# Layer 0's self product from a host-turned x in plain fp32, y kept in PSUM, and layer norm statistics taken off GpSimd

### What is the reference?

```python
def _L0_gnn_ref(h, edge_index, W_self, b_self, W_neigh, b_neigh, ln_gamma, ln_beta):
    src, dst = edge_index
    msg = h[dst] @ W_neigh.T + b_neigh
    neigh = segment_sum(msg, src) / maximum(degree(src), 1.0)[:, None]
    out = relu(h @ W_self.T + b_self + neigh)
    x = h + out
    mean = jnp.mean(x, axis=-1, keepdims=True)
    var = jnp.mean(jnp.square(x - mean), axis=-1, keepdims=True)
    return (x - mean) * jax.lax.rsqrt(var + LN_EPS) * ln_gamma + ln_beta     # inner norm

x = _layernorm(x + _L0_gnn_ref(x, ...))                                      # outer norm
x = _layernorm(x + _L1_gnn_ref(x, ...))    # relu(x @ self_w.T + agg @ neigh_w.T + biases)
x = _layernorm(x + _L2_gnn_ref(x, ...))    # weighted segment sum, then one product
x = _layernorm(x + _L3_gnn_ref(x, ...))    # attention over the edges
```

### What was edited?

The host also hands in x turned, one [128, 4, 128] block for each tile of nodes. In layer 0's node phase the transposes, the split and the twelve fp32r matmuls of a tile are replaced by four plain fp32 matmuls of that block with the whole, unsplit self weight. The product has four PSUM banks in place of two, and y and the centred y are written back into the bank. The means and the outer shift move from GpSimd to VectorE; the sum of squares reads the plain sum, with a scale of -D. The lags of layer 0's stages on ScalarE, VectorE, GpSimd and TensorE are shortened; in `sync`, the line `in_steps(sp, NT, [(0, load_next), (3, load_weights), (11 if inner else 7, store)])` stays as it is.

```diff
-            first_weights = WeightSplit(ph, [(w_neigh0, 0), (w_self0, 1)])
+            first_weights = WeightSplit(ph, [(w_neigh0, 0)])
+                sp.dma_start(w_self_whole[:], w_self0.rearrange("(c p) n -> p c n", p=P)).then_inc(whole_weight_in, 16)
...
             def squares(act, t):
-                act.wait_ge(norm.mean.sem, norm.mean.upto(t))
-                nc.scalar.activation(junk[:, t.half, :], y[:, t.slot, :], ACT.Square, bias=column(t, NEG_MEAN),
+                act.wait_ge(y_ready.sem, y_ready.upto(t))
+                nc.scalar.activation(junk[:, t.half, :], y(t), ACT.Square, bias=column(t, SUM), scale=-float(D),
                                      accum_out=column(t, SQUARES)).then_inc(norm.squares.sem, 1)
...
             if inner:
+                xt = sb("xt", [P, UNROLL, DC, P], F32, ph)
+                product_bank = [pb(f"pp_n{layer}{k}", [P, D], F32, ph) for k in range(UNROLL)]
...
             def load(sp, t):
+                if inner:
+                    if t.has(UNROLL):
+                        sp.wait_ge(node_product_done.sem, node_product_done.upto(t, UNROLL))
+                    sp.dma_start(xt[:, t.slot], x_turned[bass.ds(t.times(1), 1), :, :, :]
+                                 .rearrange("o p c n -> p (o c) n")).then_inc(xt_landed.sem(t), 16)
                 if t.has(UNROLL):
                     sp.wait_ge(y_done.sem, y_done.upto(t, UNROLL))
...
                 if inner:                                    # gpsimd
-                    in_steps(pool, NT, [(0, fetch), (2, add_beta), (3, norm1("mean", pool)),
-                                        (6, norm2("mean", pool)), (8, norm2("shift", pool))])
+                    in_steps(pool, NT, [(0, pick), (1, fetch), (2, add_beta)])
...
                 if inner:                                    # scalar
-                    stages = [(9, norm2("apply", act)), (0, high), (4, norm1("squares", act)),
-                              (7, norm2("squares", act)), (4, norm1("std", act)), (7, norm2("std", act))]
+                    stages = [(4, norm2("apply", act)), (1, norm1("squares", act)), (2, norm2("squares", act)),
+                              (1, norm1("std", act)), (2, norm2("std", act))]
...
                 def center(t):
                     dve.wait_ge(norm_inner.mean.sem, norm_inner.mean.upto(t))
-                    if t.has(2):
-                        dve.wait_ge(y2_done.sem, y2_done.upto(t, 2))
-                    nc.vector.scalar_tensor_tensor(centered[:, t.half, :], y[:, t.slot, :],
-                                                   stats[:, t.slot, NEG_MEAN:NEG_MEAN + 1],
-                                                   gamma_beta[:, 0, :],
-                                                   ALU.add, ALU.mult).then_inc(scaled_gamma.sem, 1)
+                    dve.wait_ge(norm_inner.squares.sem, norm_inner.squares.upto(t))
+                    nc.vector.scalar_tensor_tensor(bank(t), bank(t), stats[:, t.slot, NEG_MEAN:NEG_MEAN + 1],
+                                                   gamma_beta[:, 0, :], ALU.add, ALU.mult).then_inc(scaled_gamma.sem, 1)
...
                 if inner:                                    # vector
-                    stages = [(2, preact), (8, norm2("rstd", dve)), (0, low), (5, norm1("rstd", dve)),
-                              (2, residual), (4, center), (5, outer)]
+                    stages = [(1, preact), (2, norm1("rstd", dve)), (1, residual), (2, center), (1, norm1("mean", dve)),
+                              (2, outer), (3, norm2("rstd", dve)), (3, norm2("shift", dve))]
...
+                def whole_product(t):
+                    pe.wait_ge(xt_landed.sem(t), xt_landed.landed(t))
+                    if t.has(UNROLL):
+                        pe.wait_ge(y2_done.sem, y2_done.upto(t, UNROLL))
+                    for c in range(DC):
+                        last = nc.tensor.matmul(bank(t), xt[:, t.slot, c, :], w_self_whole[:, c, :],
+                                                start=c == 0, stop=c == DC - 1)
+                    last.then_inc(node_product_done.sem, 1)
```

More of the change, by code:

```diff
@@ L100, in in_steps, with build @@
     straight(range(last * UNROLL, n + deepest))
-def build(nc, x, src, dst, edge_weight, w_self0, b_self0, w_neigh0, b_neigh0, gamma, beta,
+def build(nc, x, x_turned, src, dst, edge_weight, w_self0, b_self0, w_neigh0, b_neigh0, gamma, beta,
           w_self1, b_self1, w_neigh1, b_neigh1, w_neigh2, w_qkv, out):
@@ L159, in build @@
         var_term = sb("var_term", [P, 3], F32)
-        mean_factor = sb("mean_factor", [P, 1], F32)
         last_scale = sb("last_scale", [P, NT], F32)
@@ L164, in build @@
         w_lo = [sb(f"w_lo{k}", [P, DC, D], F32R) for k in range(3)]
+        first_layer = ctx.enter_context(ExitStack())
+        w_self_whole = sb("w_self_whole", [P, DC, D], F32, first_layer)
         pool_steps = sem("pool_steps")
         rows_in = sem("rows_in")
+        whole_weight_in = sem("whole_weight_in")
         weight_landed = sem("weight_landed")
@@ L394, in _ @@
                 nc.vector.memset(ones_row[:], 1.0)
-                nc.vector.memset(mean_factor[:], -1.0 / D)
                 for k, (_, term) in enumerate(NESTED_VARIANCE):
@@ L578, in build @@
         x_landed = slots("x_landed")
+        xt_landed = slots("xt_landed")
         preact_done = Count(sem("preact_done"))
@@ L594, in __init__, with close @@
                 self.applied = Count(sem(f"{name}_applied"))
-            def close(self, n, counts=None):
-                for count in counts or (self.mean, self.squares, self.std, self.rstd, self.scale, self.applied):
+            def close(self, n):
+                for count in (self.squares, self.std, self.rstd, self.scale, self.applied):
                     count.close(n)
@@ L613, in column, with mean @@
                 return stats[:, t.slot, k:k + w]
-            def mean(eng, t):
-                eng.wait_ge(y_ready.sem, y_ready.upto(t))
-                eng.tensor_tensor(column(t, NEG_MEAN), column(t, SUM), mean_factor[:], ALU.mult)\
+            def mean(dve, t):
+                dve.wait_ge(y_ready.sem, y_ready.upto(t))
+                nc.vector.tensor_scalar(column(t, NEG_MEAN), column(t, SUM), -1.0 / D, None, ALU.mult)\
                     .then_inc(norm.mean.sem, 1)
             def squares(act, t):
-                act.wait_ge(norm.mean.sem, norm.mean.upto(t))
-                nc.scalar.activation(junk[:, t.half, :], y[:, t.slot, :], ACT.Square, bias=column(t, NEG_MEAN),
+                act.wait_ge(y_ready.sem, y_ready.upto(t))
+                nc.scalar.activation(junk[:, t.half, :], y(t), ACT.Square, bias=column(t, SUM), scale=-float(D),
                                      accum_out=column(t, SQUARES)).then_inc(norm.squares.sem, 1)
@@ L629, in std @@
                     last = nc.scalar.activation(column(t, STD + k), column(t, SQUARES), ACT.Sqrt,
-                                                bias=var_term[:, k:k + 1], scale=factor / D)
+                                                bias=var_term[:, k:k + 1], scale=factor / float(D) ** 3)
                 last.then_inc(norm.std.sem, 1)
@@ L635, in rstd, with shift @@
                 nc.vector.reciprocal(column(t, RSTD, width), column(t, STD, width)).then_inc(norm.rstd.sem, 1)
[L637 to L644, removed]
+            def shift(dve, t):
+                dve.wait_ge(norm.rstd.sem, norm.rstd.upto(t))
+                nc.vector.tensor_scalar(column(t, SHIFT, width), column(t, RSTD, width), column(t, SUM), -1.0 / D,
+                                        ALU.mult, ALU.mult).then_inc(norm.scale.sem, 1)
             def apply(act, t):
@@ L648, in apply @@
                 target_free(act, t)
-                nc.scalar.activation(target(t), y[:, t.slot, :], ACT.Identity, bias=column(t, SHIFT),
+                nc.scalar.activation(target(t), y(t), ACT.Identity, bias=column(t, SHIFT),
                                      scale=column(t, RSTD)).then_inc(norm.applied.sem, 1)
@@ L724, in rows_free @@
                         act.wait_ge(rows_scattered.sem(t), rows_scattered.landed(t, 1))
-                norm = norm_steps(norm_outer, y, y_done, stats, junk, lambda t: rows[:, t.slot, :], rows_free)
+                norm = norm_steps(norm_outer, lambda t: y[:, t.slot, :], y_done, stats, junk,
+                                  lambda t: rows[:, t.slot, :], rows_free)
                 pick_last, scatter = scatter_steps(norm_outer, cur_last, rows, y_dram)
@@ L870, in vector @@
                                        (7, norm("rstd", dve)), (5, residual), (7, norm("shift", dve)),
-                                       (2, low), (5, norm("mean", dve)), (1, run_sums),
+                                       (2, low), (1, run_sums),
                                        (7, weights.early(weights.low_chunk, dve))])
@@ L931, in node_programs @@
             cur = sb(f"cur_n{layer}", [P, UNROLL], I32, ph)
```

(99 more changed lines are left out.)

### Where does the old version spend its time?

The page is one execution under the profiler, slowest core; times in us unless marked ns, Lnnn a source line. Parts: engine busy times, 40 slices in busy tenths (PEclk is TensorE's granted clock), DMA queues, the critical chain, the costliest instruction groups (busy, mean ns, idle before and its releaser), DMA issues. The chain is left out here.

```text
span 1772.1 us, 30537 instructions
## 1 busy us (share of the span) xinstructions
PE 1464.6 (83%) x6654; PEld 1109.9 (63%) x6654; DVE 1317.9 (74%) x3397; ACT 895.8 (51%) x2091; POOL 969.1 (55%) x1440
## 2 busy tenths in 40 slices
PE   2759997878787659999999949994999999299993
PEld 1348875555555448878788837663788887266661
DVE  8969868878788858867777748884455555979994
ACT  2312126666666631138788857774333333246664
POOL 2743328888888733325555547885433330047775
PEclk9769999999999969999999979997999999599996
DMA  2046544555555445449999965564687774023332
GB/s 107 2 149 198 164 135 141 168 170 167 171 170 171 139 166 183 163 157 321 316 314 327 309 244 169 181 186 155 219 248 238 246 240 143 0 67 110 108 115 79
DMA packets 143605, 312.54 MB, mean 176 GB/s; under 512 B 20145, under 2 KB 25305, under 8 KB 143301
## 3 DMA queue, kind: packets, MB, share of 16 engines
q1 hardware_dynamic: 100836, 181.02, 30.2%
q0 software_dynamic: 42720, 130.99, 24.6%
HBM read 192.88 MB, written 123.98 MB: 179 GB/s over the span
## 5 line engine op out<-in xcount | busy, mean ns | idle before, releaser
L692 PE MATMUL pp_n<-w_hi,x_hi 128*128 128x512 f32 x632 | 263.1, 416 | 42.6 <-DVE y L1087 39.1
L692 PE MATMUL pp_n<-w_hi,x_lo 128*128 128x512 f32 x632 | 249.5, 395 | 0.0
L692 PE MATMUL pp_n<-w_lo,x_hi 128*128 128x512 f32 x632 | 249.4, 395 | 0.0
L666 POOL DMA_INDIRECT g<-neigh_rows,cur_n x158 | 157.5, 997 | 130.0 <-POOL cur_n L657 125.6
L692 PE MATMUL pp_e<-w_hi,edge_hi 128*128 128x512 f32 x480 | 201.9, 421 | 7.9 <-DVE y L858 7.5
L692 PE MATMUL pp_e<-w_hi,edge_lo 128*128 128x512 f32 x480 | 191.2, 398 | 0.0
L692 PE MATMUL pp_e<-w_lo,edge_hi 128*128 128x512 f32 x480 | 191.2, 398 | 0.0
L796 ACT ACTIVATE edge_hi<-sums 128x512 fp32r<-128x512 f32 x120 | 75.3, 628 | 225.1 <-DVE sums L829 224.9
L829 DVE TENSOR_TENSOR_SCAN sums<-same_run,sums,pt_e 128x128 f32<-128x128 f32 (+1 forms) x468 | 185.5, 457 | 1.9 <-PE pt_e L888 0.2
L692 PEld LDWEIGHTS pp_n<-w_hi,x_hi 128*128 128x128 f32 x632 | 118.7, 188 | 80.2 <-DVE x_lo L1066 40.5
L1066 DVE TENSOR_TENSOR x_lo<-pt_n,x_hi 128x512 fp32r<-128x512 f32 x158 | 108.6, 688 | 66.6 <-ACT x_hi L1041 66.6
(11 more groups left out here) (208 smaller groups left out, 4130.8 us busy)
## 6 DMA issues: line engine op xcount, KB each, us to landing
values<-done SPq DMA_DIRECT2D x234, 256.0 KB, 4.2
neigh_rows<-rows SPq DMA_DIRECT2D x80, 256.0 KB, 2.0
x<-in_x SPq DMA_DIRECT2D x78, 256.0 KB, 2.9
x<-values SPq DMA_DIRECT2D x78, 256.0 KB, 4.1
pair<-values SPq DMA_DIRECT2D x39, 512.0 KB, 5.1
out_x<-pair SPq DMA_DIRECT2D x39, 512.0 KB, 3.9
w_stage<-in_L_gnn_W SPq DMA_DIRECT2D x3, 1024.0 KB, 5.5
node_row<-sorted_src_row SPq DMA_DIRECT2D x40, 64.5 KB, 3.1
```

What stands on the lines that cost most here:

```text
L666: nc.gpsimd.indirect_dma_start(to[:, t.slot, :], None, x_dram, bass.IndirectOffsetOnAxis(ap=cur[:, t.slot:t.slot + 1], axis=0))\
L692: last = nc.tensor.matmul(bank, a[:, c, :], w[slot][:, c, w_cols], start=(c == 0 and a is hi and w is w_hi), stop=(c == DC - 1 and a is lo))
```

### How fast was the old version?

| what | before |
|---|---|
| median of three runs | 1775.0 us |
| span of the profiled execution | 1772.1 us |
| TensorE matmul busy | 1464.6 us (83%) |
| VectorE busy | 1317.9 us (74%) |
| GpSimd busy | 969.1 us (55%) |
| ScalarE busy | 895.8 us (51%) |
| layer 0's node phase, 246 to 640 us: PE, DVE, ACT, POOL busy | 291.2, 302.3, 247.6, 305.4 us |
| the same stretch: granted TensorE clock, DMA rate | 0.97, 161 GB/s |

### What did the forecast say?

The prediction took a loop through the finished tile's store slot to bound layer 0's node phase at 7.2 us a tile. The phase takes 530 us for 366, so 1775 + 164 - 9 is 1930 us, range 1885 to 1970.

### Did it help?

New time over old: 1.0807, so slower.

The changed kernel takes 1919.11 us (median of 4 runs, 1916.88 to 1920.57) against 1775.71 us before. The ratio is 1.0807, with a 95% interval of 1.0791 to 1.0822: 143 us slower.

The account below looks back on a forecast made before the run.

Parts of the forecast that it names:

- A tile every 7.2 us from the loop: Layer 0's node phase: activation waits for the store four tiles back, its root gates the next residual; 7.2 us a tile.
- The loop was to bind for 68 tiles: Layer 0's node phase: binds from about tile 7 to 75, until SyncE has no loads left; 68 x 7.2 = 490 us.
- The phase was forecast at 530 us against 366: Layer 0's node phase: 490 us of loop plus 40 for 11 tiles at 3.6, in place of 79 x 4.63.
- The shorter lags were to give back 9 us at the end: End of layer 0's node phase: the shorter lags save about 9 us.
- Without the loop 3.6 us a tile and 1685 us in all: Strongest opposing case, layer 0: activation finds its slot free, about 3.6 us a tile, kernel 1685 us; chance of faster 0.08.
- five passes over a tile: Layer 0's node phase: VectorE keeps five passes, each near 0.67 us, so work alone allows about 3.6 us a tile.
- The other forecast, 4 us a tile for fp32 matmuls and 1715 us: Variant of the loop-free case: plain fp32 matmuls fill 4 us, making 1715 us in place of 1685; no separate chance.
- The other layers were to stay: Layers other than 0: they lose only a tiny mean and stay as they are.
- VectorE's chain, fed by ScalarE's high part: Layer 0's node phase before the change: claimed as the limit at 4.63 us a tile.
- Rivals that the runs put aside: Layer 0, named for the experiments: TensorE's four fp32 matmuls at a falling clock; shortened lags with y in PSUM; no chances given.

### Why was the prediction right?

1930 us was forecast and 1919.1 measured, 143 us above the kernel before. The mechanism forecast was the one that the runs show. The cause of the 143 us is the store, not the arithmetic. The change moved ScalarE's last activation from nine steps behind to four, and left the store eleven steps behind, in one SyncE program with the loads. An activation needs the slot that the store of four tiles earlier leaves. SyncE reaches that store only after its wait for the newest residual, and the next residual needs a root that ScalarE works out behind that activation. So a closed path runs through every single tile, 6.95 us long on average where a tile took 4.63 before, and ScalarE stands idle for 4.4 us of each turn until a store has landed. With the store moved four steps earlier, to lag 7, and all else as changed, the kernel took 1686.2 us in place of 1919.1: this one number is worth 233 us.

Point by point:

- A tile every 7.2 us from the loop was forecast; the turn in the timeline takes 7.02, the mean of all 68 is 6.95. The terms were SyncE's 0.8 us from the residual's end to the store's issue (measured 0.82), 2.9 for the landing (unchanged at 2.9; 3.01 to the activation's start), 2.52 for the activation, two squares and the root (2.40 from the activation's start to the reciprocal's), 0.3 for the reciprocal and semaphores (0.09 from the reciprocal's start to the residual's) and the residual's 0.67 (0.70).
- The loop was to bind for 68 tiles, from about tile 7 to tile 75. ScalarE waited for a store exactly 68 times in the phase.
- The phase was forecast at 530 us against 366, +164. From first to last residual it took 508.2 us against 357.6, +150.6. The loop's 68 turns took 472.7 us where 490 were forecast; the phase before was put 8 us too long as well, so part of the error cancels in the difference, and what is left of it, 13 us, is most of the gap from the forecast 1930 to 1919.
- The shorter lags were to give back 9 us at the end. From the last residual's start to the last activation's end it was 7.6 us in place of 14.0, so 6.4 us came back. A start 2.3 us later, and 3.5 us gained behind the phase, were not forecast.
- Without the loop 3.6 us a tile and 1685 us in all were named. With the store at lag 7 tiles passed every 3.5 us and the kernel took 1686.2. That this came so near is luck, for the working behind it was wrong. It gave VectorE five passes over a tile; the change leaves it four (neighbour row, residual, centring, outer residual), and it was busy for 183.4 us in 200, 3.2 a tile. The pace was TensorE's, which was idle for 0.1 us in 200. The other forecast, 4 us a tile for fp32 matmuls and 1715 us, did not come true.
- The other layers were to stay. Layer 1's residuals took 255.0 us against 255.6.
- VectorE's chain, fed by ScalarE's high part, was named as the limit of the phase before. The trace does not bear that out. These are the waits of the kernel before, 300 to 500 us (us in total, times, longest), and the windows view of the same stretch (busy time and instructions of PE, PEld, DVE, ACT and POOL, granted clock, DMA share, GB/s):

```profile
ACT done L649 <- POOL stats_outer L640: 67.3, 43, 1.7
DVE x_lo L1066 <- ACT x_hi L1041: 39.8, 44, 1.0
POOL g L666 <- POOL cur_n L657: 35.8, 44, 0.8
```

```profile
300.00:500.00 200.00, 159.03 (x690) 111.81 (x691) 161.04 (x388) 132.71 (x345) 164.08 (x259) 1.00 0.56 169
```

VectorE waited for ScalarE, and ScalarE for the shift that GpSimd works out. GpSimd waited for no other engine: its 164.1 us of work and the 35.8 us between its own index copy and its gather fill the 200. So the 4.63 us a tile of the kernel before were GpSimd's, as the trace reads; no run lightens GpSimd alone. The forecast took only the measured 4.63 from this step, so the error did not reach its number.

Rivals that the runs put aside: half of TensorE's matmuls left out changed nothing (1918.1 us), so it was not the fp32 product. The kernel before, with only its store moved from lag 11 to 14, lost 113 us without any of the change. And the store merely listed ahead of the load in the same step of SyncE's program, with its lag of 11 kept, brought 1728.2 us in place of 1919.1.

What was worth having in the change is real and was hidden: with the loop open, VectorE's split, the transposes and GpSimd's small means are gone from the phase and a tile takes 24% less time (3.5 us against 4.63). Which part each of these has in it was not measured; since GpSimd set the pace before, its share taken off is the first candidate. With the loop closed all of them were off the path that set the end.

### What carries over to other kernels?

A lag in a software pipeline is a distance to every other lag, also to those in the program of the queue that only stores. When stages move closer together, recompute for each reused slot in which step its release is issued, and what stands ahead of that release in its own program: here a wait for the newest residual stood ahead of the oldest store. A closed path shared by k tiles costs its length over k, so one step of distance more or less can be worth 10% of a kernel (here 191 us of 1919), and busy shares show none of it: the sign is an engine with much idle time just ahead of one instruction, released by a DMA (here ScalarE, 158.1 us of 250 ahead of its last activation).

### What did the runs show of the hardware?

A 256 KB store's time to landing rose together with the traffic around it: 2.9 us at 152 GB/s in the changed kernel, 4.1 at 251 with the store listed ahead of the load, and 5.3 at 297 with the store four steps earlier (DMA share 0.50, 0.82 and 0.92 in the stretch of 300 to 500 us). The three kernels also issue the store at different points, and no run separates the two. In the second of them the store was still on a closed path, shared by two tiles, and the longer landing kept it at 4.17 us a tile where 3.5 had been expected.

A plain fp32 matmul of 128x128 by 128x512 is two instructions in the trace, and TensorE took 200 / 455 = 0.44 us for each when it was never idle, against a spacing of 0.23 us for one fp32r matmul (400.01 to 400.24 in the kernel before). Four plain ones make 3.5 us a tile, twelve fp32r ones about 2.8 us and the transposes about 0.6 more. So on TensorE the plain product saved nothing; what it saved was the split on ScalarE and VectorE. The Trainium skill's page "FP8 and Floating Point Precision", section "TensorE Precision Notes", says that true fp32 takes four passes through the array; the trace agrees, with 0.88 us for a whole matmul, about four times 0.23.

Two operations of GpSimd and one of VectorE took longer where they ran beside each other. In the kernel before, GpSimd's two means of a tile took 652 and 702 ns and VectorE's centring 1116 ns (means over 300 to 500 us); in one turn the first mean stands at 403.88 to 404.53 us beside the centring at 403.34 to 404.49. In the kernel before with its store at lag 14, where GpSimd's means fell into VectorE's idle time, the same instructions took 204 and 205 ns, and the centring 760. The two small means together cost GpSimd 0.9 us a tile more in the kernel before. The runs do not show why.

In the changed kernel TensorE, idle a third of the time, was granted 0.86 of its clock in 300 to 500 us (before: 1.00), and with half of its matmuls left out, and TensorE idle for about half of the time, 0.62. In both kernels there are stretches in which the weight loads come every 0.85 us in place of the 0.43 of the faster ones: 1.2 and 2.4 GHz. Neither moved the time, since TensorE was not on the loop.
